# A language-model tower: where TensorE makes k and v of the coming tiles

## What was changed

In each step of TensorE, the products of k and v of tile t+1 behind the context are taken out. In their place k of tile t+2 is made behind the transpose of the heads of tile t-1 and ahead of the heads product (`out_product`) of tile t, and v of tile t+2 behind the transpose of q' of tile t+1 and ahead of the ranks and of y. The other engines' programs are not touched.

```diff
             def sequence(p, a, half):
                 for j in range(2):
                     t = 2 * p + j
-                    na, nj = (a, 1) if j == 0 else (1 - a, 0)
                     more = live(t + 1, TILES)
                     if live(p):
                         context_product(t, j)
-                    if more:
-                        k_product(t + 1, na, nj)
-                        v_product(t + 1, na, nj)
                     if live(t + 2, TILES):
                         q_product(t + 2, p + 1, 1 - a, j)
                     if j == 1 and live(p - 2):
                         x2_transpose(p - 2, a)
                     if live(t - 1, TILES):
                         o_transpose(t - 1, 1 - j)
+                    if live(t + 2, TILES):
+                        k_product(t + 2, 1 - a, j)
                     if live(p):
                         out_product(t, j)
                     if j == 1 and live(p + 2):
                         embed(p + 2, a)
                     if more:
                         q_transpose(t + 1, 1 - j)
+                    if live(t + 2, TILES):
+                        v_product(t + 2, 1 - a, j)
                     if j == 0 and live(p - 3):
                         rank_product(p - 3)
                     if live(t - 1, TILES):
```

## The program it belongs to

```python
h = tok(x)                        # sum of three table rows, times W
h = h + attn(layernorm(h))
h = h + ffn(layernorm(h))

def attn(x):                      # 8 heads of 64, chunks of 128 tokens, no mixing between chunks
    q, k, v = split(x @ w_qkv.T)
    q_prime = exp(q * scale @ proj.T - max)        # max over the head's 64 features
    k_prime = exp(k @ proj.T - max)
    context = k_prime.T @ v                        # per head and chunk
    out = (q_prime @ context) / (q_prime @ k_prime.sum() + 1e-4)
    return out @ w_out.T + b_out

def ffn(x):                       # gate, softmax, top 2 of 8 experts, relu MLP 128 -> 512 -> 128
    ...
```

## The kernel as it stood

| | |
|---|---|
| time, median of 3 (lowest, highest) | 350.24 us (349.67, 353.17) |
| span of the profiled execution | 350.3 us |
| TensorE busy | 323.9 us (92%) |
| VectorE busy | 298.2 us (85%) |
| ScalarE busy | 256.1 us (73%) |
| GpSimd busy | 203.8 us (58%) |
| 60 to 90 us of the span: TensorE, VectorE, ScalarE busy | 29.77, 29.55, 28.44 us |
| 120 to 150 us: TensorE, VectorE, ScalarE busy | 29.42, 28.98, 27.98 us |
| granted TensorE clock, both stretches | 1.00 |

### Profiler output for the unedited kernel

One profiled execution on the slowest core, in us unless ns is written; L12 is line 12 of the kernel. 1 busy time (PEld: TensorE's weight loads), 2 busy tenths in 40 slices (PEclk: granted clock), 3 DMA queues, 4 the chain that ended last, 5 costly groups with the idle time before them and its releaser, 6 DMA issues.

```text
span 350.3 us, 11442 instructions
## 1 busy us (share of the span) xinstructions
PE 323.9 (92%) x3017; PEld 289.8 (83%) x3017; DVE 298.2 (85%) x1174; ACT 256.1 (73%) x754; POOL 203.8 (58%) x351
## 2 busy tenths in 40 slices
PE   6948999999999999999988699999999999999983
PEld 2625788888878888888877699999999999999972
DVE  6785899999979999999996488899987777778986
ACT  1636889999988989999974478776767677676730
POOL 7031151877776777877757467787874455454520
PEclk9995999999999999999998899999999999999999
DMA  6056561000000010000012022323343222227868
GB/s 169 14 185 166 174 204 76 28 26 27 33 32 34 29 34 19 34 25 34 35 36 77 19 64 74 96 82 91 109 122 84 82 65 79 79 68 207 251 172 244
DMA packets 33129, 30.45 MB, mean 87 GB/s; under 512 B 4701, under 2 KB 27320, under 8 KB 33080
## 3 DMA queue, kind: packets, MB, share of 16 engines
q1 hardware_dynamic: 25848, 18.81, 19.0%
q0 software_dynamic: 4224, 9.18, 7.6%
q10 hardware_dynamic: 3008, 1.89, 1.9%
HBM read 16.42 MB, written 13.44 MB: 85 GB/s over the span
## 4 chain that ended last, share of the span: by engine, by line
PE 54%; DVE 20%; issue 11%; ACT 5%; DMA 4%; POOL 2%; DVEq 1%; SPq 1%; ACTq 0%; POOLq 0%
PE ps_oy L1827 8%; PE ps_out L1817 8%; PE ps_v L1827 8%; PE ps_q L1817 6%; PE ps_oy L1738 3%; PE ps_out L1722 3%; PE ps_qT L1710 2%; PE ps_qT L1809 2%; DVE qk_max L1096 2%; DVE q_prime L1102 2%; PE ps_k L1817 2%; PE ps_qT L1701 2%; DVE k_prime L1102 2%; DMA seg_rows<-in_L_tok_seg_table 1%; DVE stats L1079 1%
## 5 line engine op out<-in xcount | busy, mean ns | idle before, releaser
L793 POOL DMA_INDIRECT y_dram<-heads_out,place x68 | 67.8, 997 | 46.7 <-ACT heads_out L985 37.0
L766 POOL DMA_INDIRECT slots_dram<-rows,row_id x64 | 63.8, 997 | 17.2 <-issue 16.1
L976 ACT ACTIVATE k_prime<-ps_out,b_T 128x128 f32<-128x128 f32 x105 | 31.4, 366 | 19.6 <-PE ps_out L1817 19.3
L976 ACT ACTIVATE k_prime<-ps_q,b_T 128x128 f32<-128x128 f32 x108 | 31.8, 366 | 17.4 <-PE ps_q L1817 16.7
L1827 PE MATMUL ps_oy<-w_tile,k_prime 128*128 128x128 f32 x288 | 38.3, 276 | 1.3 <-issue 1.3
L1722 PE MATMUL ps_out<-context,qT 128*128 128x130 f32 x256 | 37.5, 290 | 0.0
L1827 PE MATMUL ps_v<-w_tile,k_prime 128*128 128x128 f32 x280 | 37.1, 276 | 0.4 <-issue 0.4
L1817 PE MATMUL ps_out<-sT,w_tile 128*128 128x128 f32 x280 | 37.0, 275 | 0.0
L1738 PE MATMUL ps_oy<-out_w,oT 128*128 128x128 f32 x256 | 36.9, 289 | 0.0
L1827 PEld LDWEIGHTS ps_oy<-w_tile,k_prime 128*128 128x128 f32 x288 | 35.0, 192 | 1.8 <-issue 1.8
L1478 DVE COPY w_tile<-w_all 128x640 f32 x71 | 35.3, 497 | 0.0
(11 more groups left out here) (282 smaller groups left out, 863.0 us busy)
## 6 DMA issues: line engine op xcount, KB each, us to landing
qkv_rows<-slots_dram SPq DMA_DIRECT2D x71, 72.0 KB
y_sum<-y_dram SPq DMA_DIRECT2D x14, 256.0 KB, 3.6
w_all<-in_L_ffn_W SPq DMA_DIRECT2D x1, 2048.0 KB, 14.4
w_all<-in_L_ffn_W SPq DMA_DIRECT2D x8, 256.0 KB, 4.5
out<-h SPq DMA_DIRECT2D x6, 256.0 KB
y_dram<-heads_out,place POOLq DMA_INDIRECT x68
y_dram<-y_sum SPq DMA_DIRECT2D x2, 512.0 KB, 4.4
slots_dram<-rows,row_id POOLq DMA_INDIRECT x64, 2.3
```

The lines of the kernel that those rows point to most:

```text
L766: nc.gpsimd.indirect_dma_start(slots_dram[:, :], bass.IndirectOffsetOnAxis(row_id[:, place_of(p, a), j, k:k + 1], 0), rows[:, place_of(p, ...
L793: nc.gpsimd.indirect_dma_start(y_dram[:, :], bass.IndirectOffsetOnAxis(place[:, a, :], 0), y[:, a, :], None).then_inc(s_placed[a], 16)
L976: last = nc.scalar.activation(hT[:, a % 2, c, :], ps_up[a % 2][0][:, c * P:c * P + P], ACT.Relu, bias=b1_T[:, bass.ds(experts[0] * FC + c, ...
```

## Timing with the edit

Run time went up by 12.4%.

The changed kernel takes 395.42 us (median of four runs, 392.65 to 397.83), beside 351.56 us for the kernel before in the same session: a ratio of 1.124, 95% interval 1.117 to 1.131. It is slower by 12%, inside the forecast range of 370 to 400 us and 7 us above the forecast of 388. The execution that was profiled is the fastest of the four: 392.65 us, with a span of 390.8 us on the core.

What follows compares the result with a forecast made beforehand. The prediction took TensorE and VectorE as both nearly full in the attention stage, VectorE tighter at 9.90 us a sequence. It added 34 us for full sequences and 5 for the ends: 350 + 39 = 389; predicted 388 us, 370 to 400.

Steps and rivals of the forecast that it cites:

- TensorE would stand still for about 1.5 us in the even step: At k of tile t+2, ahead of the heads product: waits for VectorE's subtraction ending at 122.97, about 1.5 us.
- VectorE could not run ahead: Attention stage: VectorE's chain to the subtraction starts with the logits at 120.04, from TensorE's previous step, so no earlier start.
- The strongest way to the other side: Attention stage: k and v ready early let VectorE run ahead, waits like 0.36 us vanish; about 345 us, faster chance 0.04.
- VectorE would then idle 1.9 us for the ranks: Even step, behind the heads product: ranks read near 125.4 rather than 123.57, so VectorE idles 1.9 us.
- the part of v: Ahead of the ranks: the moved v product adds about 0.2 us, estimated from the spacing of the loads.
- 13.0 us for a sequence: Attention stage, logits to logits: a two-tile sequence costs about 3.1 us more, 13.0 rather than 9.9.
- the odd step's heads product: Odd step: behind k, after the subtraction ends near 129.2, it starts near 129.5 rather than 126.17.
- 34 us for full sequences: Attention stage: 11 full sequences at 3.1 us more each, 34 us.
- 5 for the rest: The five sequences at the ends, without routing or embedding: about 1 us more each, 5 us.
- Nothing was to be given back in the experts' stage: Expert stage: none of the time lost in the attention stage is recovered there.

## Review

### Why the prediction was right, and what it mis-sized

The main cause, outright: the change puts the k product of tile t+2, which can't start before VectorE has read k of tile t+1 out of the same bank, ahead of the heads product, and the heads product then doesn't start before it. VectorE in its turn waits for what TensorE makes behind the heads product, the ranks and the embedding, so that neither engine catches up. In the trace after the change TensorE's weight loads wait 34.4 us at k (23 times, between 60 and 230 us of the span), a wait that the trace before doesn't have. With k moved back by a single place, behind the heads product, the kernel took 362.07 us instead of 395.42; with k's move alone it took 393.11 us, with v's alone 352.26 us, beside about 351.6 us before.

The Trainium skill, page PSUM — Partial Sum Buffer, section Engine vs sequencer instructions, says that matmuls start and complete in program order. The trace agrees: in the sequence worked through, the heads product's loads start 0.02 us after k's load, in both steps.

Point by point:

- The forecast said that TensorE would stand still for about 1.5 us in the even step until the subtraction ends. Right: 1.68 us in the timeline, and 1.23 us in the odd step.
- It said that VectorE could not run ahead, since its chain to the subtraction starts with the logits, which come from the end of TensorE's previous step. Right: with k ready a tile earlier, the subtraction still ended 2.61 us after the logits (128.39 against 125.78), beside 2.62 us in the same sequence before (112.76 against 110.14). The strongest way to the other side, VectorE running ahead to about 345 us, did not happen because there was nothing to gain: between 60 and 230 us of the trace before, VectorE waited for k once, for 0.8 us.
- It said that VectorE would then idle 1.9 us for the ranks. Measured 1.60 us, a bit less. A second wait, for the embedding in the odd step, it didn't have at all: 1.52 us in this sequence, 13.7 us in twelve.
- It put the part of v, now ahead of the ranks, at 0.2 us of a sequence. Right: with v left in its old place the wait for the ranks was 1.38 us instead of 1.60, and the sequence 12.79 us instead of 13.00.
- It said 13.0 us for a sequence in place of 9.9. Measured 13.00 us in the sequence worked through. That the two agree so closely is luck in part, as two errors cancel. By the times that it gave, the odd step's heads product would start 9.5 us after the logits (129.5 against 120.04) and the rest of the way take 3.5 us. It started after 8.8 us (134.61 against 125.78), and the rest took 4.2 us: VectorE waited for the embedding until 136.66 and then still had 2.12 us of its own rows before the logits. In three later sequences at a full clock the two parts were 9.1 to 9.3 us and 3.8 to 3.9 us. A sequence took 12.4 us in the early ones (61.74 to 74.14, where it had been 9.6), and over all twelve sequences it was 2.9 us more on average, once the excess of two with a fallen clock is taken off: (38.1 - 3.4) / 12, with 38.1 us as the growth of the twelve together.
- The terms that were off are those beside the loop. It counted 34 us for full sequences and 5 for the rest, 39 in all; no row stood behind the 5. The twelve sequences give 34.6 without the clock, the filling of the pipeline adds 2.7, together 37 us.
- The step that was missing is TensorE's clock. The forecast priced the wait as lost time only. In two of the twelve sequences the granted clock fell to 0.50, the 1.2 GHz level, during a wait at k, and these took 14.38 and 14.89 us. With four products of a zero tile put into each wait, the clock stayed at 1.00 between 60 and 230 us and the same two sequences took 12.92 and 12.91 us, 3.4 us less together. By the medians that kernel took 390.20 us instead of 395.42; how much of these 5 us is the clock beyond the 3.4, the traces don't show.
- The sum redone from the traces is 351.6 + 37 + 3.4 = 392 us, where the forecast had 350 + 39; the execution that was profiled took 392.65 us. Why the others took up to 5 us more, and so why the median lies at 395.42, stays open.
- Nothing was to be given back in the experts' stage, it said. Right: from the thirteenth logits to the end 169.8 us, before 170.1.

On the clock, the Trainium skill, page TensorE: Matmul & The Clock Gate, section HAM oscillation — how this bites in real kernels, describes a kernel whose waits for a DMA between bursts of matmuls, of 3 to 5 us, throw the clock back to half, burst after burst. The trace agrees in kind and not in frequency: 0.50 was granted in two of twelve sequences, and the waits at k in nearly all of them are shorter, about 1.2 and 1.7 us.

### What to carry to other kernels

An instruction moved earlier in an in-order engine brings its wait along, and everything behind it pays. Before moving it, look up when its latest operand or buffer comes free, and compare that with when the engine reaches the new place: here 122.97 against 121.24 us, 1.7 us too early, in a step in which the other engine had no slack either. And where two saturated engines hand work back and forth, price the whole loop rather than one wait: in the sequence worked through, two waits of TensorE (2.9 us) came back as two waits of VectorE (3.1 us), in the other half of the step, and the sequence grew by 3.1 us, not by the sum of the four. A place without a wait can cost something too: with k at the end of the step, behind y, TensorE didn't wait at k any more, but the gate product stood behind it, and VectorE waited 0.28 us for the logits in every sequence of a kernel that took 356.48 us against 351.08.

### What was not expected of the hardware

Short waits cost clock as well as time, but not each of them: of 24 k products between 60 and 230 us, nearly all behind a wait, two were followed by a stretch at 0.50, and four in the kernel in which k alone was moved. In such a stretch eight weight loads of the heads product took 1.80 us rather than 0.97. Four useless products in each wait, about 0.22 us apart, kept the clock at 1.00 between 60 and 230 us. They ran where TensorE would have stood still and cost a sequence at most 0.1 us, and the kernel became about 5 us faster.
